# Attention's output projection as three products of rounded operands and their rests

**Trace summary.** One profiled execution on the slowest core, in us unless ns is written; L12 is line 12 of the kernel. 1 busy time (PEld: TensorE's weight loads), 2 busy tenths in 40 slices (PEclk: granted clock), 3 DMA queues, 4 the chain that ended last, 5 costly groups with the idle time before them and its releaser, 6 DMA issues. The chain is left out here.

```text
span 2335.2 us, 44298 instructions
## 1 busy us (share of the span) xinstructions
PE 2105.3 (90%) x16782; PEld 1618.2 (69%) x16782; DVE 1819.3 (78%) x2682; ACT 1309.8 (56%) x1582; POOL 779.1 (33%) x907
## 2 busy tenths in 40 slices
PE   1599999967999999999999999999599399999998
PEld 1366666646666766776766766766377299999998
DVE  5488888866989988888998879898465378888876
ACT  3233333337766767666666656664155266666664
POOL 2222222222333334333343323341136424443344
PEclk9799999988999999999999999999699699999999
DMA  5434434337666666656666656664211568888884
GB/s 141 111 128 153 153 127 171 137 121 192 168 156 169 153 170 162 161 150 169 154 172 168 159 137 170 154 172 102 91 52 64 174 206 233 237 237 237 227 236 122
DMA packets 372315, 373.46 MB, mean 160 GB/s; under 512 B 75963, under 2 KB 335803, under 8 KB 372091
## 3 DMA queue, kind: packets, MB, share of 16 engines
q1 hardware_dynamic: 344568, 349.48, 53.4%
q0 software_dynamic: 22240, 20.21, 4.2%
q10 hardware_dynamic: 5312, 1.12, 0.3%
HBM read 221.23 MB, written 83.40 MB: 130 GB/s over the span
## 5 line engine op out<-in xcount | busy, mean ns | idle before, releaser
L934 ACT ACTIVATE att_prob<-att_ps_s 128x1024 f32<-128x1024 f32 x256 | 255.5, 1023 | 345.3 <-PE att_ps_s L1155 184.3
L1029 DVE SCALAR_TENSOR_TENSOR att_prob<-att_ps_g,att_prob 128x512 f32<-128x512 f32 x512 | 328.5, 682 | 135.5 <-PE att_ps_g L1175 133.0
L470 DVE TENSOR_REDUCE prj_top<-prj_ps_s 128x2 f32<-128x1024 f32 x256 | 300.6, 1217 | 74.1 <-PE prj_ps_s L582 74.0
L1189 PE MATMUL att_ps_v<-att_prob,att_v 128*64 128x256 f32 x2048 | 281.6, 396 | 3.7 <-DVE att_acc L1038 3.7
L865 POOL TENSOR_TENSOR att_dist<-att_cm,centre 128x256 f32<-128x256 f32 x128 | 88.8, 712 | 583.6 <-DVE att_turn L1016 334.1
L1175 PEld LDWEIGHTS att_ps_g<-att_wide,att_raw 64*128 64x128 f32 x4096 | 271.5, 189 | 17.1
L1175 PE MATMUL att_ps_g<-att_wide,att_raw 64*128 64x128 f32 x4096 | 272.1, 273 | 0.0
L1155 PE MATMUL att_ps_s<-att_q,att_k 64*128 64x256 f32 x2048 | 266.2, 379 | 0.0
L1050 DVE TENSOR_TENSOR att_prob<-att_prob 128x1024 f32<-128x1024 f32 x192 | 244.2, 1272 | 0.0
L1155 PEld LDWEIGHTS att_ps_s<-att_q,att_k 64*128 64x128 f32 x2048 | 196.5, 188 | 24.7
L1189 PEld LDWEIGHTS att_ps_v<-att_prob,att_v 128*64 128x64 f32 x2048 | 125.6, 137 | 75.5 <-DVE att_acc L1038 4.9
(11 more groups left out here) (301 smaller groups left out, 5507.9 us busy)
## 6 DMA issues: line engine op xcount, KB each, us to landing
att_raw<-att_feat SPq DMA_DIRECT2D x512, 128.0 KB, 3.3
first_w<-in_w SPq DMA_DIRECT2D x40, 1024.0 KB, 5.9
ex_w<-in_w SPq DMA_DIRECT2D x38, 1024.0 KB, 5.9
att_k<-k_rows SPq DMA_DIRECT2D x64, 512.0 KB, 6.2
att_v<-v_rows SPq DMA_DIRECT2D x64, 512.0 KB, 5.7
q_rows<-prj_q_full SPq DMA_DIRECT2D x32, 512.0 KB, 2.7
k_rows<-prj_k_full SPq DMA_DIRECT2D x32, 512.0 KB, 3.5
v_rows<-prj_v_full SPq DMA_DIRECT2D x32, 512.0 KB, 4.4
```

What stands on the lines that cost most here:

```text
L470: nc.vector.tensor_reduce(top[s.i][:, t, 2 * s.j:2 * s.j + 2], ps_s[t % 2][:], op=ALU.max, axis=AX).then_inc(max_done, 1)
L934: nc.scalar.activation(out, ps_s[q % 2][:].rearrange("p e (a s) -> p e a s", a=2), ACT.Exp).then_inc(exp_done, 1)
L1029: nc.vector.scalar_tensor_tensor(out=p, in0=ps_g[:, e, :].rearrange("p (h n) -> p h n", h=H), scalar=GEO_MIN, in1=p, op0=ALU.max, op1=ALU. ...
L1189: last = nc.tensor.matmul(ps_v[64 * e:64 * e + 64, a, :], v_sb[u.i][:, DK * h:DK * h + DK], prob[u.p][:, h, :], start=True, stop=True)
```

**Timings so far.**

- time, median of 3 runs: 2338.86 us (2327.72 to 2341.66)
- profiled execution: 2336.93 us, span 2335.2 us
- TensorE busy: 2105.3 us, 90%
- VectorE busy: 1819.3 us, 78%
- ScalarE busy: 1309.8 us, 56%
- attention stage: about 560 to 1676 us of the span
- 930 to 1045 us: TensorE, VectorE, ScalarE busy: 113.52, 99.67, 76.81 of 115 us

**Reference program.**

```python
# attention, B=8, S=512, D=256, H=16 heads of 64
mn = softmax(log(clip(g, 1e-06)) + q @ k.T / 8)          # g: relu of box geometry times Wg
out = einsum('bhqk,bhkd->bqhd', mn, v).reshape(b, nq, H * D_V)
x = x + tanh(g_xattn) * (out @ Wo.T + bo)                 # the projection that is changed
x = x + tanh(g_ffn) * experts(layernorm(x))               # top 2 of 8
```

**Modification.**

`acc` is split into a rounded part (`fp32r`, by ScalarE) and the rest (by VectorE), and so is `wo`, once. Each product becomes three: high by high, high by low, low by high. `wo` itself now lies in a part of `prob[2]` until it is split in the first unit, and the first exponential into `prob[2]` waits for that. The roundings of a round's rows stand on ScalarE between the exponentials of unit 3; the rests follow the normalizations on VectorE, and the last one stands in the first quarter of unit 0.

```diff
+        acc_hi, acc_lo = (m.sb(f"acc_{n}", [P, PAIRS, RQ], F32R) for n in ("hi", "lo"))
+        wo_hi, wo_lo = (m.sb(f"wo_{n}", [P, PAIRS, D], F32R) for n in ("hi", "lo"))
...
-        wo_sb = m.sb("wo", [P, PAIRS, D])
+        wo_sb = prob[2][:].rearrange("p h s -> p (h s)")[:, PAIRS * P:PAIRS * (P + D)].rearrange("p (j d) -> p j d", j=PAIRS)
...
+        def whole(r, i):
+
+            return r * 8 + (1, 2, 4, 6)[i]
+
+        def rested(r, i):
+            return r * 8 + (3, 5, 7, 8)[i]
...
                 if u.n == 2 and q == 0:
-                    act.wait_ge(pro_pe, 1)
+                    act.wait_ge(pro_dve, 9)
...
+            def round_rows(r, half, i):
+                act.wait_ge(normed, whole(r, i))
+                nc.scalar.copy(acc_hi[:, 2 * i:2 * i + 2, :], acc[half][:, 2 * i:2 * i + 2, :]).then_inc(acc_high, 1)
...
+                tail = u.w == 3 and u.plus(-4).exists()
+                if tail:
+                    round_rows(u.r - 1, 1 - u.half, 0)
                 if u.plus(2).exists():
                     log(u.plus(2))
-                if nxt.exists():
-                    exponential(nxt, 0)
-                    exponential(nxt, 1)
-                    exponential(nxt, 2)
+                for q in range(3):
+                    if nxt.exists():
+                        exponential(nxt, q)
+                    if tail:
+                        round_rows(u.r - 1, 1 - u.half, q + 1)
...
+            for i in range(4):
+                round_rows(final.r, 1, i)
...
+            def rest(r, half, i):
+                dve.wait_ge(acc_high, r * 4 + (i + 1))
+                at = acc[half][:, 2 * i:2 * i + 2, :]
+                nc.vector.tensor_tensor(acc_lo[:, 2 * i:2 * i + 2, :], at, acc_hi[:, 2 * i:2 * i + 2, :].bitcast(F32), ALU.subtract).then_inc(normed, 1)
+
+            def split_weights():
+
+                nc.vector.tensor_copy(wo_hi[:], wo_sb).then_inc(pro_dve, 1)
+                dve.wait_ge(pro_dve, 8)
+                nc.vector.tensor_tensor(wo_lo[:], wo_sb, wo_hi[:].bitcast(F32), ALU.subtract).then_inc(pro_dve, 1)
...
                     if u.w == 3 and tail:
                         normalize(u.r - 1, 1 - u.half, c)
+                        if c > 0:
+                            rest(u.r - 1, 1 - u.half, c - 1)
+                    if u.w == 0 and c == 0 and u.plus(-8).exists():
+                        rest(u.r - 2, u.half, 3)
+                    if u.n == 0 and c == 2:
+                        split_weights()
...
+            def output(bank, half, t, js):
+
+                for j in js:
+                    at = slice(t * P, (t + 1) * P)
+                    high, low = acc_hi[:, j, at], acc_lo[:, j, at]
+                    nc.tensor.matmul(bank, high, wo_hi[:, j, :], start=j == 0, stop=False)
+                    nc.tensor.matmul(bank, high, wo_lo[:, j, :], start=False, stop=False)
+                    last = nc.tensor.matmul(bank, low, wo_hi[:, j, :], start=False, stop=j == PAIRS - 1)
+                if js[-1] == PAIRS - 1:
+                    last.then_inc(out_done, 1)
...
                         if c == 0:
-                            pe.wait_ge(normed, r * 4)
+                            pe.wait_ge(pro_dve, 9)
+                            pe.wait_ge(normed, whole(r - 1, 3))
+                        if c == 1:
+                            pe.wait_ge(normed, rested(r - 1, 3))
```

More of the change, by code:

```diff
@@ L678, in attend @@
             sem(n) for n in ("sum_in", "rec_done", "rec_in", "bc_done", "normed", "out_done", "x_ready", "x1_part", "x1_stored"))
-        last_in = sem("last_in")
+        last_in, acc_high = sem("last_in"), sem("acc_high")
+        def whole(r, i):
+            return r * 8 + (1, 2, 4, 6)[i]
+        def rested(r, i):
+            return r * 8 + (3, 5, 7, 8)[i]
         block = ctx.enter_context(nc.Block())
@@ L790, in _ @@
             load_y(first)
-            sp.dma_start(wo_sb[:], wo.rearrange("(j p) d -> p j d", p=P)).then_inc(pro_in, 16)
+            sp.dma_start(wo_sb, wo.rearrange("(j p) d -> p j d", p=P)).then_inc(pro_in, 16)
             sp.dma_start(bv_sb[:], bv).then_inc(pro_in, 16)
@@ L1112, in _ @@
             every_unit(step)
+            rest(final.r - 1, 0, 3)
             for q in range(QUADS):
@@ L1126, in _ @@
                 nc.vector.tensor_tensor(at, ps_s[i // 2][:, i % 2, :].rearrange("p (j s) -> p j s", j=2), at, ALU.mult).then_inc(normed, 1)
+                if i > 0:
+                    rest(final.r, 1, i - 1)
+            rest(final.r, 1, 3)
             for t in range(QB):
@@ L1207, in broadcast @@
                 nc.tensor.matmul(ps_x[:], spread[:], recs[:, :, RQ * i:RQ * i + RQ], start=True, stop=True).then_inc(bc_done, 1)
+            def output(bank, half, t, js):
[7 more added lines that the diff above has]
+                    last.then_inc(out_done, 1)
             def project(r, half, i):
                 t = i // 2
[L1211 to L1215, removed]
+                output(ps_x[:, t * D:(t + 1) * D], half, t, range(4 * (i % 2), 4 * (i % 2) + 4))
             for q in range(QUADS):
@@ L1246, in step @@
                         else:
-                            pe.wait_ge(normed, r * 4 + c)
+                            pe.wait_ge(normed, whole(r, c - 1))
                         broadcast(r, c)
@@ L1264, in last_rows @@
             def last_rows(r, half, t, js):
[L1266 to L1270, removed]
+                output(ps_x[:, 0:D] if t == 0 else ps_v[:, 0, :], half, t, js)
             for q in range(QUADS):
@@ L1274, in _ @@
             last_sums(0)
-            pe.wait_ge(normed, final.r * 4)
+            pe.wait_ge(normed, rested(final.r - 1, 3))
             last_rows(final.r - 1, 0, 0, range(PAIRS))
@@ L1285, in _ @@
             for i in range(4):
-                pe.wait_ge(normed, final.r * 4 + i + 1)
+                pe.wait_ge(normed, rested(final.r, i))
                 for t in range(QB):
```

**Estimate beforehand.** The prediction had TensorE and VectorE share the limit; per round 2.5 us lost and about 2.8 won, 4 to 7 us gained in all, so 2338.9 - 6 = about 2333 us, range 2316 to 2349.

**Outcome.** Run time stayed within half a per cent, up by 0.44%.

The kernel became slightly slower: 2345.51 us (median of 20 runs, 2338.82 to 2358.24) against 2336.83 us (20 runs of the kernel before), a ratio of 1.0044 with a 95% interval of 1.0032 to 1.0057. That is about 10 us more by the ratio (0.0044 x 2337); the medians differ by 8.7 us. The forecast was 2333 us.

The account below looks back on a forecast made before the run.

Parts of the forecast that it names:

- Where the limit lies: Around the projection: VectorE paces the block before it and the first quarter; TensorE's 2.1 us count only in three quarters behind.
- What a shorter product brings: Projection products on TensorE: 0.37 us for three rounded against 0.50 for fp32, 0.13 us less each, about 2.1 us per round.
- Lost and won per round: Per round of 256 queries: 2.5 us lost, about 2.8 won back, 0.3 to 0.5 gained, 4 to 7 in all.
- Where the loss arises: Three subtractions before the projection, one in its first quarter: their 2.5 us lengthen a stretch that VectorE already paces.
- The price of a rest: Each of four VectorE subtractions per round has an issue step of about 0.62 us, 2.5 us per round.
- The roundings fit: ScalarE's four roundings, 0.62 us each, stand between exponentials, wait for the normalizations and just fit.
- The way to slower that the forecast named: Roundings delay the next block's exponentials, its first multiplication waits, each round loses another 1.5 us: about 2354 us.
- Weights and end: Weights' split: some 3.5 us of VectorE once, in the first unit; at the end, longer chain and shorter products about cancel.

**Why the prediction was wrong.**

The main cause of the outcome: VectorE makes four subtractions more per round, the rests; three of them stand where VectorE already paces the loop, and they cost more than TensorE's shorter products bring. With the rests alone taken out of the changed kernel (a filled operand in their place), it took 2320.6 us, 0.9933 of the time before; with them it took 1.0044 of it. The difference is 1.1%, about 26 us. With only the three products changed and neither roundings nor rests made, the kernel took 2320.1 us.

- **Where the limit lies: right for the changed kernel.** The forecast said that VectorE paces the unit with the normalizations and the first quarter behind it, and TensorE the three quarters after. The two last quarters of that unit and the first projection quarter grew from 13.73 to 15.26 us, and the three others shrank from 16.07 to 15.09 us. The first projection quarter changed sides: with the products alone it fell from 5.29 to 4.99 us, so TensorE had set it, and with the rests it is 5.54 us whether the products are short or fp32 (5.56).
- **What a shorter product brings: mis-sized, and the step that turned the sign.** With it the three quarters were to give back 3 x 0.52 = 1.56 us per round; they gave 0.98. The forecast took 0.13 us off each product, 0.52 us per quarter of four, from averages of two stages: 0.50 us for an fp32 product, 0.37 for three rounded ones. Measured from start to start, the quarters fell from 5.36 to 5.05 us, 0.31 us. The four fp32 products take 1.93 us and not 2.0. The twelve rounded ones step at 0.12 us, but their group takes 1.63 us and not 1.47, because the first one is followed after 0.22 us and the last one only after 0.21 us. In the experts' stage, rounded products follow rounded products and such changes are rare. The Trainium skill, page "FP8 and Floating Point Precision", section "TensorE Precision Notes", counts four passes for a true fp32 product; this trace agrees, as 1.93 / 4 = 0.48 us is four steps of 0.12 us, so three passes save at most a quarter of the group.
- **Lost and won per round: the loss right, the gain too large.** The forecast was 2.5 us lost to four subtractions and 2.8 won from shorter quarters and closing gaps, 0.3 to 0.5 us gained. In VectorE's stream four rests added 2.40 us, but its gaps in the projection unit closed by only 1.88 us (3.72 to 1.84), which leaves 0.52 us lost. Of the 1.88 us, 0.94 came from the shorter products, and 0.94 were closed by the rests themselves: with roundings and rests in place and the fp32 products kept, the gaps were 2.78 us. At the forecast's 0.52 us three shorter quarters make 1.56 of its 2.8 us, 0.6 too many; it breaks the other 1.2 us down no further, and they were 0.3 too many. The error of about 0.9 us per round makes 13 us in 14 rounds, the distance from 2333 to 2346 us.
- **Where the loss arises: three rests, not four.** The forecast let all four lengthen the stretch that VectorE paces. Against the kernel without rests, the two last quarters with normalizations and the first projection quarter are 1.71 us longer together, and the quarter behind them is the same (4.98 and 4.99 us). The fourth rest fell where a gap of 1.28 us followed.
- **The price of a rest: right.** A rest took 0.60 us of VectorE's stream in the gapless stretch, 0.68 us by its duration, against 0.62 forecast. The Trainium skill, page "VectorE: DVE Perf Modes", section "The TRN2 errata", gives 691 ns for an fp32 operation of two tensors with 512 elements; the duration of 0.68 us agrees, but the stream paid only the step of 0.60 us.
- **The roundings fit: right.** With ScalarE's roundings kept and the rests gone, the time was that of the products alone (0.9933 and 0.9924, whose intervals overlap). With the roundings gone and the rests kept, it was 1.0049, no better than the whole change. The way to slower that the forecast named, in which roundings delay exponentials, did not happen, though the time came out on its side.
- **Weights and end: nearly right.** The split of the weights took 3.5 us of VectorE in the first unit, and the first round grew by 0.1 us (60.1 to 60.2). From the last geometry product to the first load of the next stage it took 48.4 us against 47.2, a loss of 1.2 us where the forecast had none. These are single profiled runs. They also reached the first geometry product 2.1 us apart (542.2 and 540.1 us); four further kernels, which have the changed kernel's instructions up to there, reached it between 540.6 and 542.3 us, so this difference is not shown to be the change's.

The Trainium skill, page "Perfetto Trace Analysis", section "Optimization Strategy", says that the most contended engine can change between regimes of a kernel. Here it changes within 40 us: by shares of the whole span TensorE (90%) was the limit and VectorE (78%) had room, and the room was not where the work was put.

**What to carry to other kernels.**

When work moves from the busiest engine to one that has room on average, look up whether that engine has a gap in the very place that receives it: here three subtractions of 0.6 us in a gapless stretch cost 1.7 us, and the fourth, ahead of a gap, cost nothing. Whether all four would be free in the quarters that have gaps was not tried. Take the price of a group of products from start to start in its own surroundings, with the instruction ahead and the one behind, and not from busy time per instruction in another stage. Adding and removing each half of such a trade by itself shows its two sizes at once; here they were a gain of 0.8% and a loss of 1.1%.

**What was not expected of the hardware.**

A change between fp32 products and rounded ones cost about 0.1 us at either end of a group. The first rounded product was followed after 0.22 us and the last after 0.21, where steps within the group were 0.12 us. Whether the format or the change of operand shapes causes it was not tried; the fp32 group in the same place took 1.92 us from its start to the next work, which is 16 steps of 0.12 us, four for each product, and leaves no room for such a loss.

Behind the loop the granted clock differed between kernels. The stretch from the last geometry product to the gathering of the last sums, as window, length, busy times of TensorE and the weight loads, VectorE, ScalarE and GpSimd, clock, DMA share and GB/s, is shown for before, after, and the kernel without rests:

```profile
1631.05:1653.62 22.57, 18.82 (x111) 10.35 (x112) 14.47 (x18) 0.00 (x0) 0.00 (x0) 0.70 0.00 1
```

```profile
1636.54:1659.55 23.01, 18.90 (x122) 10.45 (x123) 16.28 (x21) 1.24 (x2) 0.00 (x0) 0.63 0.00 1
```

```profile
1619.14:1636.30 17.16, 13.03 (x122) 8.48 (x123) 14.29 (x18) 1.24 (x2) 0.00 (x0) 1.00 0.00 1
```

Without rests TensorE kept 2.4 GHz and was through 5.9 us sooner than with the whole change, where the mean was 0.63, that is part of the time at 1.2 GHz. What made the difference is not known: in the 30 us or so ahead of the stretch the clock was 1.00 in all of them and TensorE busy for 92 to 93% of the time, and the kernels with the products alone and without roundings had 0.75 and 0.71 there. VectorE's three more rests in the stretch, 1.8 us by their step, may be a part of the 5.9 us too. These are single profiled runs. From the first geometry product to the last, the loop took 1094.3 us with the whole change and 1078.1 us without rests, 16.2 us apart, or 18.7 if the longer first round with the filled operand (62.7 against 60.2 us) is counted out. So most of the 26 us between the two kernels lies in the loop, and up to 6 may be the clock's doing behind it. 1.71 us in the three quarters, times 14, are 24 us; N0 and N1, which were 0.27 us shorter with the whole change, and the other units make up for part of the distance to 18.7.
